# Order of row groups, lag between two pipelines and early weight loads in a two-layer vision kernel

### What is the reference?

```python
# layer 0
x = x + deformable_conv(_ln_c(x), w_off, w_conv)                 # 3x3, offsets from a convolution
t = _to_tokens(x)
t = t + moe(_ln_t(t))       # softmax router over 8 experts, the 2 best mixed: sum_k p_k * (x @ expert_w[i_k] + b)
x = _from_tokens(t, x)
# layer 1
f = fft2(_ln_c(x)); re, im = f.real, f.imag
x = x + real(ifft2((alphas @ re + betas @ im) + 1j * (betas @ re - alphas @ im)))
t = _to_tokens(x); h = _ln_t(t)                                  # t: 4 x 16384 x 128
probs = softmax(h @ gate_w.T + gate_b, axis=1)                   # 64 experts choose over the tokens
vals, idx = top_k(probs over tokens, 8)                          # per image and expert
pooled = sum_k h[idx_k] * vals_k
o = [gelu([pooled, 1] @ weight1[e]), 1] @ weight2[e]             # weight1 64x129x512, weight2 64x513x128
t[idx_k] += o * vals_k
out = _from_tokens(t, x)
```

### Which lines change?

Four things are changed.

1. Both pipelines take an image's groups from the two ends inwards: the front in the order 0, 31, 1, 30, ..., the back in the order 31, 0, 30, 1, .... The mirrored group that the back needs is then always the front's group of the same number, and `LAG` becomes 11. The list has 144 steps. The buffer of mirrored input shrinks from 35 groups to 10.
2. The weights and constants of the second phase are loaded by eight DMAs within step 4 of the first phase.
3. The first three chunks of the last phase's weights are loaded in 12 parts of 512 KB, one in each of steps 118 to 129 of the second phase. The ring has eight places; the three that are filled early are later the last phase's token buffers.
4. The matmul with the expert bias, and its wait for the bias weights (`pb`), goes from the start of a group's accumulation to its end.

```diff
+NEXT = {"ew": [128, 8, 128], "iw": [128, 136], "ebm": [128, 128], "rb": [128, 8], "al": [128, 128],
+        "gw": [128, 2, 128], "gb": [128, 1], "rev": [128, 128]}
...
+        if s == 4:
+            put(t0 + 6, "weights")
...
+            elif o[0] == "weights":
+
+                for n in NEXT:
+                    e.dma_start(k[n][:], ins[n][:]).then_inc(next_in, 16)
...
+        w.wait_ge(next_in, 16 * len(NEXT))
...
-LAG = GI + 7
-XU = 3
-NU = GI + XU
+LAG = 11
+NU = 10
...
+NCH, EC, NW, AHEAD = 8, 8, 8, 3
+CHUNKS = [(1, 0)]
+for _c in range(1, NCH):
+    CHUNKS += [(1, _c), (2, _c - 1)]
+CHUNKS.append((2, NCH - 1))
...
+def chunk_part(pw, ins, i, part):
+
+    m, c = CHUNKS[i]
+    n = EC // 4
+    t = pw[:, i * 4096 + part * 1024:i * 4096 + part * 1024 + 1024].rearrange("p (e h) -> p e h", e=n)
+    return t, chunk_source(ins, m, c * EC + part * n, n)
...
+        if 0 <= s - NG + 10 < 4 * AHEAD:
+            out.append(("ahead", s - NG + 10))
...
-def units():
-
-    free, unit, freed_by = list(range(NU)), [], [0] * NG
-    for G in range(NG):
-        if G >= NU:
-            g = G - NU
-            b, h = divmod(g, GI)
-            free.append(unit[b * GI + GI - 1 - h])
-            freed_by[G] = g + 1
-        unit.append(free.pop(0))
-    return unit, freed_by
...
+def group_b(n):
+
+    b, i = divmod(n, GI)
+    return b * GI + (GI - 1 - i // 2 if i % 2 else i // 2)
+
+
+def group_c(n):
+
+    b, i = divmod(n, GI)
+    return b * GI + (i // 2 if i % 2 else GI - 1 - i // 2)
+
+
+def place_b(g):
+    b, h = divmod(g, GI)
+    return b * GI + (2 * h if h < GI // 2 else 2 * (GI - 1 - h) + 1)
...
-    return d[G * 512:G * 512 + 512, :].rearrange("(r w) c -> w r c", w=128)
+    g = group_b(G)
+    return d[g * 512:g * 512 + 512, :].rearrange("(r w) c -> w r c", w=128)
...
-    h = G % GI
+    h = group_c(G) % GI
...
-        w.wait_ge(w_in, 16 * 4)
...
-                w.wait_ge(pb_in[G % NPC], 16 * (G // NPC + 1))
-                e.matmul(ZE[u][:, :, :], ebm[:, :], pb[:, G % NPC, :], start=True, stop=False)
                 for x in range(4):
-                    e.matmul(ZE[u][:, :, :], ew[:, x, :], P[:, G % NPB, :, x, :], start=False, stop=False)
+                    e.matmul(ZE[u][:, :, :], ew[:, x, :], P[:, G % NPB, :, x, :], start=(x == 0), stop=False)
             elif stage == "experts2":
                 for x in range(4, 8):
-                    t = e.matmul(ZE[u][:, :, :], ew[:, x, :], P[:, G % NPB, :, x, :], start=False, stop=(x == 7))
-                t.then_inc(mixed, 1)
+                    e.matmul(ZE[u][:, :, :], ew[:, x, :], P[:, G % NPB, :, x, :], start=False, stop=False)
+                w.wait_ge(pb_in[G % NPC], 16 * (G // NPC + 1))
+                e.matmul(ZE[u][:, :, :], ebm[:, :], pb[:, G % NPC, :], start=False, stop=True).then_inc(mixed, 1)
...
-                w.wait_ge(placed, G // GI * GI + GI)
+                w.wait_ge(placed, G + 1)
                 w.wait_ge(x3_ready, G)
                 for r in range(4):
-                    t = e.matmul(ZC[:, r, :], xf[:, unit[source(G)], 3 - r, :], al[:, :], start=True, stop=True)
+                    t = e.matmul(ZC[:, r, :], xf[:, G % NU, 3 - r, :], al[:, :], start=True, stop=True)
...
-                w.wait_ge(filtered, freed_by[G])
-                e.copy(xf[:, unit[G], :, 0:1], xn[:, u, :, 0:1])
-                e.copy(xf[:, unit[G], :, 127:0:-1], xn[:, u, :, 1:128]).then_inc(placed, 1)
+                w.wait_ge(filtered, G + 1 - NU)
+                e.copy(xf[:, G % NU, :, 0:1], xn[:, u, :, 0:1])
+                e.copy(xf[:, G % NU, :, 127:0:-1], xn[:, u, :, 1:128]).then_inc(placed, 1)
...
-        e.dma_start(ew[:, :, :], ins["ew"][:, :, :]).then_inc(w_in, 16)
-        e.dma_start(iw[:, :], ins["iw"][:, :]).then_inc(w_in, 16)
-        e.dma_start(al[:, :], ins["al"][:, :]).then_inc(w_in, 16)
-        e.dma_start(gw[:, :, :], ins["gw"][:, :, :]).then_inc(w_in, 16)
-        for t, n in ((rb, "rb"), (gb, "gb"), (rev, "rev")):
-            e.dma_start(t[:, :], ins[n][:, :]).then_inc(const_in, 16)
-        e.dma_start(ebm[:, :], ins["ebm"][:, :]).then_inc(const_in, 16)
         for stage, G in order:
             if stage == "load":
-                b, h = divmod(G, GI)
+                b, h = divmod(group_b(G), GI)
...
-                g = G + 1 if G % GI < GI - 1 else G + 1 - GI
-                w.wait_ge(x2_out[G % 3], 16 * (G // 3 + 1))
-                w.wait_ge(x2_out[g % 3], 16 * (g // 3 + 1))
+
+                g = group_c(G)
+                for n in (place_b(g), place_b(g + 1 if g % GI < GI - 1 else g + 1 - GI)):
+                    w.wait_ge(x2_out[n % 3], 16 * (n // 3 + 1))
...
+            elif stage == "ahead":
+
+                dst, src = chunk_part(k["pw"], ins, G // 4, G % 4)
+                e.dma_start(dst, src).then_inc(k["w_in"][G // 4], 16)
...
-    NP_, NCH, EC, NGR, NW, NX = B // 2, 8, 8, 16, 7, 6
-    wb = S("d_wb", [128, NW, 4096])
+    NP_, NGR, NX = B // 2, 16, 6
+    wb = S("d_wb", [128, NW - AHEAD, 4096])
...
-    xt = S("e_x", [128, NX, 4, 128]); xo = S("e_o", [128, NX, 512])
+
+    xt = k["pw"][:, 0:NX * 512].rearrange("p (n r c) -> p n r c", n=NX, r=4)
+    xo = k["pw"][:, NX * 512:NX * 1024].rearrange("p (n x) -> p n x", n=NX)
...
+    def ring(i):
+        i %= NW
+        return k["pw"][:, i * 4096:i * 4096 + 4096] if i < AHEAD else wb[:, i - AHEAD, :]
...
-        w.wait_ge(w_in[place[c] % NW], 16 * (place[c] // NW + 1))
+
+        i = place[c]
+        w.wait_ge(w_in[i % NW], 16 * (i // NW + 1) + (48 if i % NW < AHEAD else 0))
...
-        for i, (m, c) in enumerate(chunks):
+        for i in range(AHEAD, len(CHUNKS)):
+            m, c = CHUNKS[i]
             if i >= NW:
-                used, last = chunks[i - NW]
+                used, last = CHUNKS[i - NW]
```

More of the change, by code:

```diff
@@ L281, in phase_a @@
     x1_out = [sem(f"x1_out{i}") for i in range(2)]
-    border_out = sem("border_out")
+    border_out, next_in = sem("border_out"), sem("next_in")
     win_in = [sem(f"win_in{i}") for i in range(NWH)]
@@ L844, with chunk_view, chunk_source @@
 NS = NG + LAG
+NCH, EC, NW, AHEAD = 8, 8, 8, 3
[3 more added lines that the diff above has]
+CHUNKS.append((2, NCH - 1))
+def chunk_view(t, m):
+    return t.rearrange("p (e h) -> p e h", e=EC) if m == 1 else t.rearrange("p (e c o) -> p e c o", e=EC, c=4)
+def chunk_source(ins, m, e0, n):
+    if m == 1:
+        return ins["w1"][e0:e0 + n, 0:128, :].rearrange("e d h -> d e h")
+    return ins["w2"][e0:e0 + n, 0:512, :].rearrange("e (p c) o -> p e (c o)", c=4)
+def chunk_part(pw, ins, i, part):
[3 more added lines that the diff above has]
+    return t, chunk_source(ins, m, c * EC + part * n, n)
 def order_b():
@@ L889, in phase_bc @@
     S = lambda name, shape, dt=F32: ctx.enter_context(nc.sbuf_tensor(name, shape, dt))
-    ew = S("b_ew", [128, 8, 128]); iw = S("b_iw", [128, 136]); ebm = S("b_ebm", [128, 128])
-    rb = S("b_rb", [128, 8]); al = S("b_al", [128, 128]); gw = S("b_gw", [128, 2, 128]); gb = S("b_gb", [128, 1])
-    rev = S("b_rev", [128, 128])
+    ew, iw, ebm, rb, al, gw, gb, rev = (k[n] for n in ("ew", "iw", "ebm", "rb", "al", "gw", "gb", "rev"))
     x1 = S("b_x1", [128, NX1, 4, 128]); P = S("b_P", [128, NPB, 4, 8, 128]); xf = S("b_xf", [128, NU, 4, 128])
@@ L911, in phase_bc @@
     sem = lambda n: ctx.enter_context(nc.semaphore("b_" + n))
-    w_in, const_in, summed_w, centred, collected = (
-        sem(n) for n in ("w_in", "const_in", "summed_w", "centred", "collected"))
+    summed_w, centred, collected = (sem(n) for n in ("summed_w", "centred", "collected"))
     read, p_turned, mixed, turned2, scale_turned, filtered, turned3, gated = (
@@ L936, in phase_bc @@
     order = order_b()
-    unit, freed_by = units()
     users = {}
@@ L946, in moves @@
         return sum(len(shifted_rows(g)) for g in range(G % 3, G + 1, 3))
-    def source(G):
-        b, h = divmod(G, GI)
-        return b * GI + GI - 1 - h
     def tensor(e):
         w = Once(e)
-        w.wait_ge(w_in, 16 * 4)
         for j in range(2):
@@ L960, in tensor @@
         e.matmul(X[:, 136:392], k["ones"][:, :], gw[:, :, :], start=True, stop=True).then_inc(summed_w, 1)
-        w.wait_ge(const_in, 16 * 4)
         w.wait_ge(centred, 5)
@@ L1071, in scalar @@
             elif stage == "sums":
-                b, h = divmod(G, GI)
+                b, h = divmod(group_c(G), GI)
                 w.wait_ge(top_ready, G + 1)
@@ L1178, in vector @@
                 w.wait_ge(x2_in[G % 3], 16 * moves(G))
-                w.wait_ge(x_free, users["turn_scale", source(G)] + 1)
+                w.wait_ge(x_free, users["turn_scale", G] + 1)
                 w.wait_ge(x3_out[G % 3], 16 * moves(G - 3) if G >= 3 else 0)
@@ L1183, in vector @@
                     t = e.scalar_tensor_tensor(out=x3t[:, G % 3, r, :], in0=ZC[:, r, :],
-                                               scalar=rsr[:, source(G), 3 - r:4 - r], in1=x2r[:, G % 3, r, :],
```

(31 more changed lines are left out.)

### What did one profiled run look like?

How to read it: one execution, slowest core, us unless ns; L and a number is a source line. 1 busy time by engine, 2 the same in 40 slices (tenths; PEclk the granted TensorE clock), 3 DMA queues, 4 the chain that set the end, 5 groups by cost and what they waited for, 6 DMA issues and landing times. The chain is left out here.

```text
span 4083.4 us, 88599 instructions
## 1 busy us (share of the span) xinstructions
PE 3799.8 (93%) x31447; PEld 2475.3 (61%) x31447; DVE 2587.2 (63%) x8511; ACT 1809.6 (44%) x4685; POOL 1597.7 (39%) x2857
## 2 busy tenths in 40 slices
PE   7999999999999999999968999999999999986458
PEld 5666666666666666666644445665666656654245
DVE  4444444444444444444428888999999999976633
ACT  4555555555555555555511112444444444456124
POOL 5454544555454544545412222323333233344210
PEclk9999999999999999999979999999999999989755
DMA  5454454554554545444426667777777777744879
GB/s 118 93 100 93 90 93 94 99 94 90 93 94 99 95 89 92 90 91 91 77 68 255 251 250 272 264 278 270 269 271 265 279 262 277 260 154 127 335 275 396
DMA packets 611531, 709.81 MB, mean 174 GB/s; under 512 B 62112, under 2 KB 494112, under 8 KB 594704
## 3 DMA queue, kind: packets, MB, share of 16 engines
q1 hardware_dynamic: 505616, 630.17, 53.7%
q10 hardware_dynamic: 104448, 71.85, 5.8%
q0 software_dynamic: 1024, 2.10, 0.1%
HBM read 521.20 MB, written 181.63 MB: 172 GB/s over the span
## 5 line engine op out<-in xcount | busy, mean ns | idle before, releaser
L362 PE MATMUL a_ob<-a_sr,wcv 128*128 128x512 f32 (+3 forms) x2820 | 1082.1, 518 | 0.8 <-DVE a_xo L492 0.8
L432 ACT COPY a_sr<-a_sb 128x576 f32<-128x576 f32 (+7 forms) x1296 | 621.9, 562 | 900.5 <-PE a_sb L347 892.9
L347 PEld LDWEIGHTS a_sb<-a_tt,a_win 32*128 32x128 f32 x19008 | 659.2, 186 | 258.4 <-issue 242.8
L347 PE MATMUL a_sb<-a_tt,a_win 32*128 32x144 f32 x19008 | 752.2, 301 | 12.8 <-ACT a_sr L432 11.5
L517 POOL TENSOR_TENSOR a_sx<-a_hh 128x576 f32<-128x576 f32 x260 | 378.3, 1455 | 925.5 <-DVE a_hh L469 917.4
L362 PEld LDWEIGHTS a_ob<-a_sr,wcv 128*128 128x128 f32 x2820 | 491.6, 191 | 279.0 <-issue 231.2
L1087 DVE TENSOR_TENSOR b_P<-b_P,b_x 128x1024 f32<-128x1024 f32 x512 | 620.3, 1212 | 0.0
L469 DVE TENSOR_SCALAR a_hh<-a_hh 128x576 f32<-128x576 f32 (+1 forms) x128 | 59.5, 465 | 839.2 <-ACT a_hh L411 839.2
L1217 POOL TENSOR_TENSOR b_ss<-b_st 128x12 f32<-128x12 f32 (+2 forms) x167 | 35.5, 213 | 1094.0 <-DVE b_pp L1162 957.5
L990 PE MATMUL b_z<-b_P,b_ew 128*128 128x512 f32 x1024 | 461.2, 593 | 0.0
L993 PE MATMUL b_z<-b_P,b_ew 128*128 128x512 f32 x1024 | 460.3, 592 | 0.0
(11 more groups left out here) (182 smaller groups left out, 5283.3 us busy)
## 6 DMA issues: line engine op xcount, KB each, us to landing
b_P<-pd SPq DMA_DIRECT2D x128, 2048.0 KB, 7.5
a_win<-xtp SPq DMA_DIRECT2D x2144, 36.0 KB
a_xin<-in_x SPq DMA_DIRECT2D x128, 256.0 KB, 6.0
xtp<-a_tn ACTq DMA_DIRECT2D x128, 256.0 KB, 2.3
x1d<-a_xo SPq DMA_DIRECT2D x128, 256.0 KB, 5.6
b_x<-x1d SPq DMA_DIRECT2D x128, 256.0 KB, 7.4
x2d<-b_xa SPq DMA_DIRECT2D x128, 256.0 KB, 2.7
d_wb<-in_w SPq DMA_DIRECT2D x16, 2048.0 KB, 18.6
```

The source lines that it names most:

```text
L347: t = e.matmul(d[:, 0:3 * m_, :, NU_ * i:NU_ * i + NU_], win[32 * q:32 * q + 32, half_of(Q, j) % NWH, NWIN // 3 * h + i, :], m, start=(j = ...
L362: t = e.matmul(ob[:, r:r + m, :], k["wcv"][:, 3 * (2 - kr) + kx, :], rows[:, :, t_, :], start=(t_ == 0 and r == 0), stop=(t_ == 8))
L432: a = e.copy(bass.AP(d.tensor, d.offset, [list(d.ap[0]), [1152, ni], [1536, nk], [32, 4], [1, m]]), bass.AP(v.tensor, v.offset, [list(v.ap ...
```

### How fast was the old version?

| | |
|---|---|
| time, median of 3 (lowest to highest) | 4091.42 us (4090.9 to 4093.28) |
| profiled execution, own time | 4085.3 us |
| its span | 4083.4 us |
| busy share of the span | PE 93%, weight load 61%, VectorE (DVE) 63%, ScalarE 44%, GpSimd 39% |
| mean granted TensorE clock | 0.958 |
| DMA | 709.81 MB, mean 174 GB/s |

### What was predicted before the run?

The prediction took each second-phase step to cost what its busiest engine takes. Its terms, 66 + 4 + 8 - 2 = 76 us off 4091.4, gave about 4015 us, between 4003 and 4031 us.

### Did it help?

New time over old: 0.9764, so faster.

The changed kernel takes 3993.95 us (median of 4, 3989.36 to 4001.1) against 4091.16 us for the kernel before on the same chip: a ratio of 0.9764, 95% interval 0.9747 to 0.9781, so 97 us less (90 to 104 by the interval). Timed again later, with the kernel before on the same chip, it took 4000.28 us against 4089.86 us, a ratio of 0.9778 (0.9762 to 0.9794), 90 us less. The forecast was 76 us. The profiled execution has a span of 3990.2 us, 93.2 us less than before.

What follows compares the result with a forecast made beforehand.

Steps and rivals of the forecast that it cites:

- this mechanism: Second phase: 28 steps with the front alone and 28 with the back alone become 28 with both, 66 us off.
- the moved bias matmul is neutral: Second phase: moving the expert-bias matmul to the end of a group's accumulation neither gains nor costs time.
- the front's lone step: Second phase: a step with the front pipeline alone takes 10.5 us, from 38 products in 100 us.
- the start of the phase: Start of the second phase: with weights already there, the first matmul's 4.7 us wait shrinks, 4 us off.
- the last phase: Last phase: three chunks loaded ahead and a ring of eight remove 8 us of TensorE's 18.64 us wait for weights.
- no cost in the second phase: Second phase: loading 6 MB in twelve steps, at a DMA share already 0.76, was forecast to cost 2 us.
- The rival of the prediction: Second phase: at lag 11, waits between pipelines add 0.8 us to each of 117 steps, about 4109 us; slower 0.03.

### Why was the prediction right in its direction and too small in its size?

**The main cause.** The kernel became about 97 us faster (90 us when timed again) mainly because 28 steps in which only the front pipeline ran and 28 in which only the back one ran became 28 in which both run. With the new order of groups and the shorter lag alone done to the kernel before, the second phase took 1578.3 us in place of 1649.6, 71 us less (67 us, 60 to 73, by the times of whole executions). With the back 25 steps behind the front in place of 11, at the same order of groups, it was 35.0 us longer again, 2.5 us for each of the 14 pairs of lone steps: 10.70 + 3.63 - 11.81. The prediction had this mechanism and put it at 66 us.

**Why a lone step is dear.** A step with the front alone takes 10.7 us although VectorE has 83.88 us of work in 100: once a step it stands idle for 1.57 us until GpSimd has the scales ready. This is VectorE's timeline of the kernel before in two lone steps:

```profile
2310.97 0.19 DVE L1119 TENSOR_TENSOR b_lg<-b_lr,b_rs 128x32 f32<-128x32 f32 x1 [1.57 <-POOL b_rs L1233]
...
2321.64 0.19 DVE L1119 TENSOR_TENSOR b_lg<-b_lr,b_rs 128x32 f32<-128x32 f32 x1 [1.57 <-POOL b_rs L1233]
```

The back pipeline has VectorE work of its own. In the tail of the kernel before, 40 us hold 11 steps of the back alone (all engines, TensorE first, VectorE third):

```profile
3680.00:3720.00 40.00, 28.20 (x177) 23.58 (x176) 31.37 (x124) 31.18 (x101) 23.75 (x78) 1.00 0.52 146
```

That is 2.85 us of VectorE a step, beside 8.95 us of the front (83.88% of 10.67). The two sum to 11.80 us, the length of a step with both, so VectorE's idle time is filled: the back adds only 1.1 us to the step, where alone it takes 3.6 us. The Trainium skill advises such a mixing ("Perfetto Trace Analysis", section "Optimization Strategy"): where the most-contended engine changes over time, "performance may be improved by interleaving those regimes". This case's trace agrees, with 2.5 us a pair of steps; the busiest engine was TensorE with the front alone (91.32 of 100 us) and VectorE with the back alone (31.37 of 40).

**What failed: "the moved bias matmul is neutral".** The prediction put this part of the change at nothing and gave no reason. The changed kernel with this matmul and its wait put back at the start of a group has a second phase of 1579.5 us in place of 1565.2 (1566.3 in a second execution), so the move is worth 13 to 14 us. The page of the kernel before had a row for it that the prediction passed over, 19.2 us of TensorE idle at this matmul for the transfer of the bias weights:

```profile
L988 PE MATMUL b_z<-b_pb,b_ebm 128*128 128x512 f32 x256 | 136.7, 616 | 19.5 <-DMA b_pb<-pd 19.2
```

What the runs show in its place: TensorE's own step is 11.62 us and VectorE's 11.79. TensorE runs ahead by 0.17 us a step, and about half of what it waits for the bias weights is this lead, which costs nothing. Where the wait is longer than the lead, TensorE's gate matmul for the back pipeline comes late, ScalarE waits for it before it computes the front's exponentials, and VectorE waits for those. With the matmul put back VectorE lost 6.4 us so in 108 steps and 4.6 us more in a single one of 17.03 us, while the early chunks were being loaded; the steps came to 11.88 us in place of 11.79. At the end of the group, some 8 us later, TensorE never waits for the bias weights, and VectorE sets the pace throughout. The rest of the 14 us, about 3 us, is in the tail, in steps at the lower clock (below).

**What was mis-sized: the front's lone step.** The three step lengths were read as counts of instructions in windows: 38 products in 100 us gave 10.5 us a step, 68 in 200 us gave 11.8, 44 norms in 40 us gave 3.64. One product more or less in 100 us is 2.6%. With the order and the lag alone changed, by the start times of instructions that come once a step, the 28 lone steps of the front that went had cost 297.9 us (10.64 each), the 28 of the back 103.0 us (3.68 each), and the 28 more with both cost 329.3 us (11.76 each): 71.6 us. So the 10.5 was short, by 4 us in 28 steps, and the other two were right to 1 us. Beside the whole change the back's 28 steps come to 107.9 us, 3.85 each. The difference is the clock: in the tail of the kernel before, the granted clock was at the lower of its two levels (0.50, 1.2 GHz) for about 20 us, after TensorE had been busy 1.59 of 4 us; the changed kernel spent only 3 to 4 us so. The kernel with the order and the lag alone still had 17 us at the lower clock and the one with the bias matmul put back some 7, against 3 to 4 in all five profiled executions with the bias matmul at the end of the group. How the bias matmul would lengthen this stretch was not followed. All engines in windows of 4 us, before and then after:

```profile
3624.00:3628.00 4.00, 1.59 (x9) 0.93 (x7) 2.88 (x13) 2.34 (x9) 2.98 (x5) 0.94 0.51 140
3628.00:3632.00 4.00, 3.27 (x14) 2.87 (x14) 2.33 (x9) 1.40 (x5) 2.89 (x4) 0.50 0.21 59
...
3644.00:3648.00 4.00, 3.86 (x14) 3.53 (x15) 1.58 (x8) 2.34 (x8) 2.15 (x7) 0.50 0.48 131
```

```profile
3648.00:3652.00 4.00, 3.02 (x13) 2.19 (x12) 2.00 (x8) 1.93 (x6) 2.70 (x5) 0.67 0.22 61
3652.00:3656.00 4.00, 2.89 (x20) 2.57 (x21) 2.92 (x11) 2.79 (x10) 1.66 (x5) 1.00 0.34 88
```

Steps of the tail took 4 to 7 us while the clock was low and 3.2 to 3.8 us after it.

**What held: the start of the phase.** Forecast 4 us; from the last matmul of the check between the phases to the first of the second phase 2.5 us pass in all six profiled executions with the early loads and 7.2 us in the two without, so 4.7 us. That these loads cost the first phase nothing is not shown: its length differs by up to 10 us between executions.

**What held in direction only: the last phase.** Forecast 8 us of an 18.64 us wait, because the ring of weights grows only from seven places to eight. The direction held, and in the profiled pair of before and after the last phase is 4.5 us shorter. The 18.64 us were misread: they are the time of the last chunk from issue to landing, while TensorE waited only 6.9 us in all for chunks, so 8 us were more than there was to save there. After the change it waited 3.0 us. Without the early load of chunks the last one landed 94 to 95 us after the start of the phase with eight places and 98 to 99 us with seven, so the place is worth 2 to 5 us; with the early load it landed at 91.4 to 92.6 us, so that is worth 2 to 4 us more. That three chunks of 5 us each save so little is plain from the DMA engines: with the early chunks in place they stand idle for about 14 us, as the ring is full and the first matmul has not come. The first use comes 1.7 us earlier in exchange (46 us after the start of the phase in place of 47.6).

**What held: no cost in the second phase.** The prediction took off 2 us for 6 MB moved in twelve steps. The steps stayed at 11.79 us with the DMA share at 0.88, so the cost was nil: the 118 steps took 1390.7 and 1390.9 us with the early chunks and 1390.9 us without them. It was nil with the bias matmul at the end of its group; with it at the start stands the one step of 17.03 us. The rival of the prediction, waits between pipelines that now follow each other closely, did not come: in the changed kernel none of the 108 steps read in the middle of the phase is over 11.9 us.

**The sum.** 71 for the order, 13 for the bias matmul, 5 for the start, 4.5 for ring and early chunks: some 94 us, beside 93.2 in the profiled pair and 97 and 90 by the medians. The forecast had 66, 0, 4 and 8, less 2. The 13 us that stood at nothing are the largest part of the miss.

**How the page was misread.** With both pipelines TensorE showed 98.89 of 100 us busy and VectorE 97.65, and the prediction let both stand as the limit. The Trainium skill ("Trainium Kernel Development and Optimization", section "Performance Expectations") warns that matmul busy time is a bad metric for how close a kernel is to roofline, because matmuls are pipelined. The runs agree that it does not show which engine sets the pace: TensorE at 100.00 us busy in 100 went through a step in 11.79 us, and in 11.62 us wherever it had room to run ahead. Two engines so near to each other, 1.5% apart, are the very case in which a wait of one is passed on to the other.

### What carries over to other kernels?

Where two pipelines share the engines, the price of the lag between them is the number of lone steps times (front alone + back alone - both), and those three lengths are to be read from the start times of an instruction that comes once a step, over as many steps as there are. A row of waits on an engine that is not the pace-setter is not to be struck out at once: compare the two engines' own paces, and move a wait to the latest place in the program order at which its data can be used, which cost nothing here. A transfer in the chain is shown from issue to landing; what an engine waits for it is in the engine's own rows. Loading ahead into a ring buys little where the ring is full before its first use; count how many pieces are left to stream after the first use, with and without.

### What was not expected of the hardware?

The first phase, with the same program in six profiled executions, ended up to 10 us apart (the second phase's first router matmul at 2116.7 to 2126.8 us), while the second phase repeated within 1.3 us (1565.2, 1566.3, and 1566.4 and 1565.1 us in the two runs without early chunks). Small effects of a part are better read from the stretch of the trace in which the part lies than from the time of the whole: by the latter the two runs without early chunks stood 4 to 10 us from the changed kernel, by the former 1.3 us or less in the second phase and 1 to 11 us in the last.
